# Layer normalisations as ScalarE activations, and a value bias folded into an output bias, in a four-layer graph attention kernel

## The edit

`norm` moves from VectorE to ScalarE: eight Identity activations with scale 1/sqrt and bias -mean/sqrt, each a column with one value for every row. VectorE makes the bias columns in one small product (`nb`). The inner normalisation of layer 2 goes the same way, and `gam` becomes two operations of 128x1024, times gamma and plus beta. The value bias of layer 2 (the layer 3 of the change's name, counted from 1) goes through the softmax, whose weights add up to 1 in each of the 8 chunks, so it is folded into the output bias once: TensorE forms bv times Wo (`bb`), and VectorE adds 8 times that to the output bias (`bo2`). The value copy of layer 2 becomes a plain copy on ScalarE (`vc`). The planner has the new durations and so forms a new order.

```diff
     "act": dict(
+                norm=3.1, vc=0.92, pres=1.1, ...
     "dve": dict(
-                ... stat=2.25, gam=4.34, norm=2.15, ...
+                ... stat=2.25, gam=2.45, nb=0.16, bo2=0.2, ...
@@ def layer_norm(t, b, s, added, *inputs):
         step(t, ("stat", b, s), added)
         step(t + 4.0, ("rs", b, s), ("stat", b, s))
+        step(t + 4.5, ("nb", b, s), ("rs", b, s))
+        step(t + 5.0, ("norm", b, s), ("nb", b, s))
         if s == 2:
-            step(t + 5.0, ("gam", b), ("rs", b, s), *inputs)
-        else:
-            step(t + 5.0, ("norm", b, s), ("rs", b, s))
+            step(t + 8.0, ("gam", b), ("norm", b, s), *inputs)
@@ ScalarE
+                elif name == "norm":
+                    b, st = key
+                    dst = xb[X_OF[st]]
+                    act.wait_ge(s_nb, nth["nb", b, st])
+                    for t in range(NT):
+                        ins = nc.scalar.activation(dst[:, t, :], dst[:, t, :], ACT.Identity, bias=nbs[st % 4][:, t:t + 1],
+                                                   scale=rstds[st % 4][:, t:t + 1])
+                    ins.then_inc(s_norm, 1)
+                elif name == "vc":
+                    b, = key
+                    use = ("v", 2, b)
+                    act.wait_ge(*filled(use))
+                    if b:
+                        act.wait_ge(s_av, nth["av", 2, b - 1, 2 * NT - 1])
+                    nc.scalar.activation(vals[2][:, :, :], l3d(slot(use)), ACT.Copy).then_inc(free_sem(use), 1)
@@ VectorE
+                elif name == "bo2":
+                    dve.wait_ge(*filled(("bb",)))
+                    nc.vector.scalar_tensor_tensor(boB[2][:, :], slot(("bb",))[:, 0:P], float(NT), boB[2][:, :], ALU.mult, ALU.add)\
+                        .then_inc(free_sem(("bb",)), 1)
@@ gam
-                    for t in range(NT):
-                        ins = nc.vector.scalar_tensor_tensor(xb[2][:, t, :], xb[2][:, t, :], mv[:, t, 0:1], gammaB[:, :],
-                                                             ALU.subtract, ALU.mult)
-                    link(ins)
-                    for t in range(NT):
-                        ins = nc.vector.scalar_tensor_tensor(xb[2][:, t, :], xb[2][:, t, :], rstd[:, t:t + 1], xb[0][:, t, :],
-                                                             ALU.mult, ALU.add)
-                    ins.then_inc(s_gam, 1)
-                elif name == "norm":
-                    b, s = key
-                    dst = xb[X_OF[s]]
-                    mv, rstd = mvs[s % 4], rstds[s % 4]
-                    dve.wait_ge(s_rstd, nth["rs", b, s])
-                    for t in range(NT):
-                        ins = nc.vector.tensor_scalar(dst[:, t, :], dst[:, t, :], mv[:, t, 0:1], rstd[:, t:t + 1],
-                                                      ALU.subtract, ALU.mult)
-                    ins.then_inc(s_norm, 1)
+                    link(nc.vector.tensor_tensor(xb[2][:, :, :], xb[2][:, :, :],
+                                                 gammaB[:, :].unsqueeze(1).broadcast_to([P, NT, P]), ALU.mult))
+                    nc.vector.tensor_tensor(xb[2][:, :, :], xb[2][:, :, :], xb[0][:, :, :], ALU.add).then_inc(s_gam, 1)
+                elif name == "nb":
+                    b, st = key
+                    i = st % 4
+                    dve.wait_ge(s_rstd, nth["rs", b, st])
+                    if nth[stage] > 1:
+                        dve.wait_ge(s_nb, nth[stage] - 1)
+                    nc.vector.scalar_tensor_tensor(nbs[i][:, :], mvs[i][:, :, 0], -1.0, rstds[i][:, :], ALU.mult, ALU.mult)\
+                        .then_inc(s_nb, 1)
@@ TensorE
+                elif name == "bb":
+                    mm(o[:, 0:P], bv2[:, :].broadcast_to([P, P]), wt[2, "o"][:, :], start=True, stop=True).then_inc(s_xw, 1)
```

More of the change, by code:

```diff
@@ L41 @@
 BANKS = 8
-ONE_BANK = ("sc", "tbc", "mt", "den", "av")
+ONE_BANK = ("sc", "tbc", "mt", "den", "av", "bb")
 LONG = ("gmm", "l1mm")
-PSUM_USES = ("ut", "ht", "wout", "tops", "tbc", "val", "xt", "bc", "val1", "q", "k", "v", "mx", "mt", "sc", "out")
+PSUM_USES = ("ut", "ht", "wout", "tops", "tbc", "val", "xt", "bc", "val1", "q", "k", "v", "mx", "mt", "sc", "out", "bb")
 WORK = {
-    "pe": dict(tops=1.75, tbc=0.32, val=1.9, gmm=1.77, ut=0.95, ht=0.95, wout=1.95, xt=0.98, bc=1.72, val1=1.0, q=1.78, k=1.8,
+    "pe": dict(bb=0.3, tops=1.75, tbc=0.32, val=1.9, gmm=1.77, ut=0.95, ht=0.95, wout=1.95, xt=0.98, bc=1.72, val1=1.0, q=1.78, k=1.8,
                v=1.92, mx=0.47, mt=0.15, sc=0.45, den=0.87, av=0.9, out=1.9, l1mm=1.9),
-    "act": dict(pres=1.1, gev=0.92, gev1=0.5, htc=0.92, rowc=1.0, rowx=1.15, wg=0.26, rs=0.48, xtc=0.92, rho1=1.12, wg1=0.22,
+    "act": dict(norm=3.1, vc=0.92, pres=1.1, gev=0.92, gev1=0.5, htc=0.92, rowc=1.0, rowx=1.15, wg=0.26, rs=0.48, xtc=0.92, rho1=1.12, wg1=0.22,
                 hi=1.01, mrw=0.2, mxe=1.25, mln=0.25, u3=0.52, ex=0.49, rc=1.26, adjt=0.3, pow=2.2),
-    "dve": dict(mul=1.25, hn=1.0, xadd=1.12, xadd1=1.26, stat=2.25, gam=4.34, norm=2.15, top=1.4, tau=1.28, dm=0.4,
+    "dve": dict(mul=1.25, hn=1.0, xadd=1.12, xadd1=1.26, stat=2.25, gam=2.45, nb=0.16, bo2=0.2, top=1.4, tau=1.28, dm=0.4,
                 vp=0.7, top1=1.3, dm1=0.25, vm1=0.65, l1=1.35, lo=1.2, vb=1.13, mxr=1.17, mrl=0.2, mto=0.1, mu=0.62, absn=0.6, abs8=0.65, edm=1.2, lw=3.0),
@@ L203, in project @@
                  *(("sc", layer, b - 1, 2 * NT - 1, h) for h in range(4) if b))
-        use(t + 12.0, ("v", layer, b), ("vb", layer, b), x)
-        step(t + 13.0, ("vb", layer, b), ("v", layer, b), when(b, "av", layer, b - 1, 2 * NT - 1))
+        copied = ("vc", b) if layer == 2 else ("vb", b)
+        use(t + 12.0, ("v", layer, b), copied, x)
+        step(t + 13.0, copied, ("v", layer, b), when(b, "av", layer, b - 1, 2 * NT - 1))
     def main_unit(t, layer, b, i):
@@ L223, in main_unit @@
             use(t + 4.6, ("den", b, i), ("rc", 2, b, i), ("clip", b, i, 0), ("clip", b, i, 1))
-            use(t + 5.6, ("av", 2, b, i), ("mu", 2, b, i), ("den", b, i), ("vb", 2, b))
+            use(t + 5.6, ("av", 2, b, i), ("mu", 2, b, i), ("den", b, i), ("vc", b))
             step(t + 5.6, ("rc", 2, b, i), ("den", b, i), drained_two_before(i))
@@ L230, in main_unit @@
         else:
-            step(t + 4.0, ("av", 3, b, i), *(("ex", 3, b, i, h) for h in range(4)), ("vb", 3, b), when(jt, "av", 3, b, i - 1))
+            step(t + 4.0, ("av", 3, b, i), *(("ex", 3, b, i, h) for h in range(4)), ("vb", b), when(jt, "av", 3, b, i - 1))
             if jt == 0:
@@ L305, in stages @@
         step(t0 + 56.0, ("ld", b, 5), ("st", b, 1), *seq.x_freed_by(("ld", b, 5)))
-        step(t0 + 90.0, ("res", b, 2), ("ld", b, 2))
+        step(t0 + 90.0, ("res", b, 2), ("ld", b, 2), when(not b, "bo2"))
         step(t0 + 90.0, ("res", b, 5), ("ld", b, 5))
@@ L356, in stages @@
     step(80.0, ("lw",), ("loads", 3))
+    use(150.0, ("bb",), ("bo2",), ("lw",))
+    step(151.0, ("bo2",), ("bb",))
     for stage, freed_by in uses.items():
@@ L549, in build @@
         bcol = {(l, n): sb(f"b{n}{l}", [P, 1]) for l in (2, 3) for n in "qk"}
-        bvB = {l: sb(f"bv{l}", [P, P]) for l in (2, 3)}
+        bv2 = sb("bv2", [P, 1])
+        bv3 = sb("bv3", [P, P])
         boB = {l: sb(f"bo{l}", [P, P]) for l in (2, 3)}
@@ L575, in build @@
         rstds = [sb(f"rstd{i}", [P, NT]) for i in range(4)]
+        nbs = [sb(f"nb{i}", [P, NT]) for i in range(4)]
         mcol = sb("mcol", [P, 32])
@@ L610, in build @@
         s_rstd = sem("rstd_ready")
+        s_nb = sem("mean_times_rstd")
         s_gam = sem("inner_norm_done")
@@ L710, in build @@
             LOADS += [(bcol[l, n][:, :], BIAS[l][n].rearrange("(p o) -> p o", o=1)) for n in "qk"]
-            LOADS += [(bvB[l][:, :], BIAS[l]["v"].rearrange("(o n) -> o n", o=1).broadcast_to([P, P])),
+            LOADS += [(bv2[:, :], BIAS[2]["v"].rearrange("(p o) -> p o", o=1)) if l == 2 else
+                      (bv3[:, :], BIAS[3]["v"].rearrange("(o n) -> o n", o=1).broadcast_to([P, P])),
                       (boB[l][:, :], BIAS[l]["o"].rearrange("(o n) -> o n", o=1).broadcast_to([P, P]))]
@@ L873, in _ @@
                     pool.wait_ge(*x_loaded(b, s))
+                    if s == 2:
+                        pool.wait_ge(*freed(("bb",)))
                     bias = {2: boB[2], 5: betaB, 3: boB[3]}[s]
@@ L1153, in _ @@
                     b, = key
-                    mv, rstd = mvs[2], rstds[2]
-                    dve.wait_ge(s_rstd, nth["rs", b, 2])
+                    dve.wait_ge(s_norm, nth["norm", b, 2])
                     dve.wait_ge(s_res, nth["res", b, 5])
-                    for t in range(NT):
-                        ins = nc.vector.scalar_tensor_tensor(xb[2][:, t, :], xb[2][:, t, :], mv[:, t, 0:1], gammaB[:, :],
-                                                             ALU.subtract, ALU.mult)
-                    link(ins)
-                    for t in range(NT):
```

(26 more changed lines are left out.)

## The program it belongs to

```python
def _layernorm(x, axis=-1, eps=1e-05):
    m = jnp.mean(x, axis=axis, keepdims=True)
    v = jnp.var(x, axis=axis, keepdims=True)
    return (x - m) / jnp.sqrt(v + eps)
...
    def _L2_gnn_ref(x, adj_matrix, Wq, bq, Wk, bk, Wv, bv, Wo, bo, gamma, beta):
        ...
        v = (x @ Wv.T + bv).reshape(B, N, H, Dh).transpose(0, 2, 1, 3)
        ...
        attn = jax.nn.softmax(scores, axis=-1)
        ctx = jnp.einsum('bhnjc,bhjcd->bhnd', attn, vc)
        ctx = ctx.transpose(0, 2, 1, 3).reshape(B, N, Dout)
        out = ctx @ Wo.T + bo
        out = out + x
        mu = jnp.mean(out, axis=-1, keepdims=True)
        var = jnp.mean(jnp.square(out - mu), axis=-1, keepdims=True)
        out = (out - mu) * jax.lax.rsqrt(var + EPS) * gamma + beta
        return out
...
    x = _layernorm(x + _L0_gnn_ref(x, adj, adj[None], ...), axis=-1)
    x = _layernorm(x + _L1_gnn_ref(x, adj, L1_gnn_W, L1_gnn_a), axis=-1)
    x = _layernorm(x + _L2_gnn_ref(x, adj, ...), axis=-1)
    x = _layernorm(x + _L3_gnn_ref(x, adj, ...), axis=-1)
    return x
```

## Baseline

| | |
|---|---|
| profiled execution, time / span | 2064.86 us / 2063.0 us |
| granted TensorE clock, mean | 0.933 |
| TensorE (PE) busy | 1735.1 us (84%) |
| VectorE (DVE) busy | 1624.6 us (79%) |
| ScalarE (ACT) busy | 1168.7 us (57%) |
| GpSimd (POOL) busy | 586.8 us (28%) |
| other inner-norm line on VectorE, L1158, x64 | 17.3 us |
| TensorE's loads waiting for the exponentials of L1020 and L993 | 78.0 and 100.2 us |
| TensorE waiting for VectorE's L1106, loads and matmuls | 129.4 and 80.1 us |
| four exponentials of 128x512 in a row on ScalarE | 2.06 us |
| last normalisation pass (eight operations) on VectorE | 2.13 us, from 2057.24 us |

### One profiled run, no edit

The page is one execution under the profiler, slowest core; times in us unless marked ns, Lnnn a source line. Parts: engine busy times, 40 slices in busy tenths (PEclk is TensorE's granted clock), DMA queues, the critical chain, the costliest instruction groups (busy, mean ns, idle before and its releaser), DMA issues. The chain is left out here.

```text
span 2063.0 us, 30466 instructions
## 1 busy us (share of the span) xinstructions
PE 1735.1 (84%) x10360; PEld 667.7 (32%) x10360; DVE 1624.6 (79%) x2811; ACT 1168.7 (57%) x2115; POOL 586.8 (28%) x413
## 2 busy tenths in 40 slices
PE   3466788878889988998899988998799989998777
PEld 1022432423243423533253323433143425322212
DVE  5999899789988898879978898879977785365261
ACT  4100234325765567555765567455755696697585
POOL 6000145313430254104430344114420451253000
PEclk8678899979999999999999999999999999999859
DMA  7564443154314522253305521353214311400210
GB/s 277 192 212 143 123 134 102 32 177 135 112 37 144 158 93 72 90 178 114 107 32 159 167 95 51 111 162 108 93 32 136 106 31 48 132 26 17 78 36 11
DMA packets 144952, 219.81 MB, mean 107 GB/s; under 512 B 10080, under 2 KB 86368, under 8 KB 144800
## 3 DMA queue, kind: packets, MB, share of 16 engines
q1 hardware_dynamic: 143648, 213.68, 33.4%
q10 hardware_dynamic: 1152, 4.19, 0.5%
HBM read 177.61 MB, written 40.11 MB: 106 GB/s over the span
## 5 line engine op out<-in xcount | busy, mean ns | idle before, releaser
L1106 DVE SCALAR_TENSOR_TENSOR ring<-rho,cj,edges 128x1024 f32<-128x1024 f32 x512 | 699.0, 1410 | 114.4 <-PE psX L1430 52.3
L1020 ACT ACTIVATE pair<-psX 128x512 f32<-128x512 f32 x1024 | 542.5, 605 | 263.2 <-PE psX L1469 262.7
L858 POOL TENSOR_SCALAR pair<-pair 128x1024 f32<-128x1024 f32 x256 | 325.7, 1284 | 613.4 <-ACT pair L1020 612.9
L1468 PE MATMUL psX<-qs,ks 96*128 96x512 f16 (+1 forms) x1024 | 399.4, 390 | 35.6 <-DVE chunk L1324 14.6
L1469 PE MATMUL psX<-absent,identb 128*128 128x512 fp8e4 x1024 | 397.1, 388 | 0.0
L1375 PE MATMUL psX<-ring,vp 128*32 128x512 f32 x2048 | 282.6, 675 | 100.4 <-DVE ring L1106 80.1
L1296 DVE CUSTOM_DVE_ANT_0 psX<-psX,absrow 128x1024 f32<-128x1024 f32 x256 | 309.5, 1234 | 50.7 <-PE psX L1452 50.1
L993 ACT ACTIVATE psX<-psX,mcol 128x1024 f32<-128x1024 f32 x256 | 278.3, 1088 | 111.2 <-DVE mcol L1296 110.5
L1494 PE MATMUL psX<-pair,vals 128*32 128x512 f32 x2048 | 280.0, 614 | 4.0 <-ACT den_log L1031 2.3
L868 POOL TENSOR_TENSOR U<-U,chunk 128x512 f32<-128x512 f32 x112 | 170.7, 1524 | 284.0 <-DVE chunk L1324 283.8
L1468 PEld LDWEIGHTS psX<-qs,ks 96*128 96x128 f16 (+1 forms) x1024 | 100.8, 98 | 382.6 <-issue 180.7
(11 more groups left out here) (127 smaller groups left out, 1496.5 us busy)
## 6 DMA issues: line engine op xcount, KB each, us to landing
edges<-edge_d SPq DMA_DIRECT2D x128, 512.0 KB, 3.3
rho<-rows_d SPq DMA_DIRECT2D x64, 512.0 KB, 5.4
absrow<-absent_d SPq DMA_DIRECT2D x64, 256.0 KB, 2.6
xb<-xs_d SPq DMA_DIRECT2D x32, 512.0 KB, 4.4
parts_d<-hilo SPq DMA_DIRECT2D x32, 512.0 KB, 5.0
xs_d<-xb SPq DMA_DIRECT2D x24, 512.0 KB, 3.2
qs<-parts_d SPq DMA_DIRECT2D x48, 256.0 KB, 4.0
ks<-parts_d SPq DMA_DIRECT2D x48, 256.0 KB, 3.9
```

The lines of the kernel that those rows point to most:

```text
L858: nc.gpsimd.tensor_scalar(tile, tile, math.exp(CLIP), math.exp(-CLIP), ALU.min, ALU.max).then_inc(s_clip, 1)
L1020: nc.scalar.activation(pair[:, 2 * (m % 2) + h // 2, (h % 2) * HALF:(h % 2 + 1) * HALF], slot(use), ACT.Exp)\
L1106: nc.vector.scalar_tensor_tensor(g_buf(stage), rho_buf(("rho", b, h)), cj[:, b % 2, jt, h:h + 1], edges[:, e % EDGES, :], ALU.max, ALU.mul ...
L1468: mm(o, ks[l][0:n_rows, h, jt * P:(jt + 1) * P], qs[l][0:n_rows, h, cols], start=True, stop=False)
```

## Timing with the edit

New time over old: 1.0079, so slower.

The changed kernel takes 2079.71 us (median, 2077.71 to 2083.78), the kernel before beside it 2064.57 us: ratio 1.0079, 95% interval 1.0062 to 1.0096. It is slower by 15 us. The profiled execution spans 2077.9 us (2063.0 before); VectorE is busy 1531.8 us (1624.6 before), ScalarE 1297.8 us (1168.7), TensorE 1744.9 us (1735.1).

The account below looks back on a forecast made before the run. The prediction took TensorE to set the pace from 550 to 1840 us, with VectorE holding it up before. Savings of 8 us (start) and 5 us (steady stages) less 5 us (tail) gave 8 us saved: 2058 us, between 2036 and 2078.

Parts of the forecast that it names:

- the tail: Last stages, where each normalisation is waited for: some 1.5 us longer each, for the last three 4 to 5 us lost.
- The strongest way to slower: 3.1 us ScalarE blocks stand before exponentials: 3 us more a batch and the tail, less the start, about 2085 us.
- The start: Before 550 us VectorE holds TensorE up; its two stages there shed about 14 us, of which 8 counted as saved.
- The steady stages: Five stages with TensorE at 91%: 1 us saved in each, 5 us in all.
- The durations: Normalisation 3.1 us on ScalarE against 2.4 us on VectorE, 123 us in all; VectorE sheds about 95 us.

## Looking back

### Why the prediction was wrong

- **The outcome.** The forecast was 2058 us, between 2036 and 2078, and faster; measured were 2079.71 us against 2064.57 us before, a ratio of 1.0079 (1.0062 to 1.0096).
- **The main cause.** Nine of the 40 normalisations, those that run after 1620 us, make the loss in the last stages, 13 of the 15 us: there VectorE has room and ScalarE has little, and ScalarE's exponentials release the PSUM banks that TensorE waits for. From the store of graph 4 to the last store the kernel before takes 441.9 us and the changed one 455.0 us. With those nine back on VectorE and the other 31 left on ScalarE this stretch takes 441.6 us and the kernel 2067.96 us, a ratio of 0.9996 (0.9978 to 1.0014); with only those nine on ScalarE the ratio is 1.0058 (1.0038 to 1.0078). In both the planner formed a new order, so these two runs show the move together with its order.
- **The step that failed: the tail.** The prediction priced it as latency of the last three normalisations, 1.5 us each, 4 to 5 us, and took ScalarE, at 63% of the span after the change, for no bound. The latency of one was sized about right (1.25 us measured for the last one, below); the number of normalisations that count, nine and not three, and ScalarE's time were missed, and the last stages lost 13.1 us in place of 4 to 5. The average hid the last stages: from 1618 to 1840 us ScalarE was busy 172.8 of 222 us already before the change. Both halves of the price were tested with the nine on VectorE. An additional VectorE operation of about 1.3 us ahead of each cost 6.9 us. Eight additional activations on ScalarE for each, into a buffer that nobody reads, 28.7 us in all, cost 22.4 us, and when the planner laid the order around them the kernel still took 1.0103 of the time before. So time on ScalarE is enough for a loss of this size, without a normalisation moved. The two effects do not add up to the 13.4 to 17.6 us that moving the nine cost (7 and 22 would be 29), and they are not apart: a block on ScalarE also stands ahead of the next normalisation's logarithm. In the changed kernel the 1/sqrt of two of the nine was ready 3.7 and 3.8 us after their statistics instead of 0.6 us, with the additional activations that of three 3.7 to 5.7 us after. How the loss divides between waiting chains and displaced exponentials is not settled.
- **The strongest way to slower** was named as this mechanism, blocks on ScalarE ahead of exponentials, at 2085 us, but as 3 us in every batch. Most of the loss came in the last stages, 13.1 us in three graphs, and only about 6 us in the four stages ahead of them. The list of waits would not have shown it: what TensorE's loads waited for the two kinds of exponentials was 78.0 and 100.2 us before and 96.1 and 75.6 us after, a smaller sum. The chain that ended last shows it: around 1745 us it ran through TensorE's matmuls before, and through two blocks of normalising activations after, 4.4 us longer. Another 6.5 us were lost between 1619 and 1737 us, with one moved normalisation, and what carried them is not shown.
- **The start.** VectorE's relief was to save 8 us before 550 us. The lead was 6.6 us at the store at 479 us, near the forecast, but it did not last: 4.4 us at 700 us, and 1.1 us behind by 1163 us. Over the profiles of all eight kernels, one of each, the first lead stands (478 to 483 us with the early normalisations on ScalarE, 485 to 487 us with them on VectorE), the second does not (697 to 705 against 702 to 705 us).
- **The steady stages.** One us a stage, 5 in all, was to be saved. VectorE went from 187.5 to 171.8 us in a stage of 216 us while TensorE stayed at 196.5 us; from the store of graph 0 to that of graph 4 the kernel before took 912.9 us and the changed one 919.0 us. So 6 us were lost where 5 were to be saved. This belongs to the 31 early normalisations and the order formed for them: the five kernels with them on ScalarE took 919 to 925 us there, the three with them on VectorE 913 to 916 us. What in it costs the time is open. Against the folded bias alone they leave no gain (0.9996 against 0.9977, intervals that overlap).
- **The durations** held: 123 us forecast for the normalisations on ScalarE, 126.6 us measured, eight in a row in 3.18 us; VectorE shed 92.8 us, forecast about 95. The last normalisation, from the statistics to the store, shows the longer chain plainly:

```profile
2070.31 0.30 ACT L957 ACTIVATE lnv<-mv,consts 128x8 f32<-128x8 f32 x1 [5.89 <-DVE mv L1098]
2070.64 0.21 ACT L959 ACTIVATE rstd<-lnv 128x8 f32<-128x8 f32 x1
2070.88 0.17 DVE L1193 SCALAR_TENSOR_TENSOR nb<-mv,rstd 128x8 f32<-128x8 f32 x1 [0.61 <-ACT rstd L959]
2071.08 3.18 ACT L965 ACTIVATE xb<-xb,nb,rstd 128x128 f32<-128x128 f32 x8 [0.23 <-DVE nb L1193]
2074.29 0.40 SPq L811 DMA_DIRECT2D out_dram<-xb  x1
```

  Here a product of 0.17 us and a pass of 3.18 us stand where VectorE's pass took 2.13 us, and from 1/sqrt's logarithm to the store it is 3.98 us instead of 2.73 us.
- **The value bias** folded into the output bias was no part of the loss: alone, with all normalisations on VectorE, the kernel took 2063.61 us, a ratio of 0.9977 (0.9962 to 0.9993).

The Trainium skill, page Perfetto Trace Analysis, section Optimizing Scalar/DVE Operations, says that moving work from VectorE to ScalarE may make sense when VectorE is saturated. The trace agrees at both ends: VectorE was busy 195.2 of 220 us before 550 us, where the lead arose, and 132 of 222 us in the stage where the loss arose. In between, at 187.5 of 216 us, it was nearly as full and the move gained nothing.

### What to carry to other kernels

Decide a move between engines stage by stage, not by the busy share of the whole span: here VectorE was the fuller engine on average (79% against 57%) and the emptier one in the last stages, where the move cost most. Time on an engine whose short results release another engine's buffers was dear here at 78% of a stage. A dummy load on it, with every order kept, shows that price, but the trace has to be read for chains that the load lengthens as well. A code helper that serves early and late stages alike can choose its engine by stage.

### What the runs showed that was not expected

ScalarE's time in the last stages came back as kernel time for the greater part: 28.7 us of activations whose result nothing read cost 19 to 22 us, and laying the order around them gave nothing back (1.0096 and 1.0103). TensorE's granted clock also fell there: 0.98 from 1618 to 1840 us before the change, 0.98 with the nine on VectorE, but 0.96 after the change and 0.95 with the same nine alone on ScalarE, where TensorE was busy 196 to 198 us instead of 203 to 204 us. The clock carries at most a part of the loss: from the store of graph 4 to that of graph 5, where 11 us are lost, it was 1.00 before and 0.97 after, an estimate of at most 6 us, and in the piece around 1745 us, 4.4 us longer, it was 1.00 in both. Over the whole span it was 0.933 before and 0.934 after. Whether the clock fell because TensorE waited more was not tested.
